# Moving work between engines in the state-space stage: mask product to GpSimd, skip term to TensorE, another order on ScalarE and VectorE

## What was changed

- The product of decay and masked B-C (`mix`) is made by POOL, right behind the decayed x of the tile before, and no longer by DVE.
- The skip is a product on PE: two matmuls per tile of the turned x with a diagonal of D (`skip_diag`, made by POOL ahead of the stage), added into the same PSUM bank as the output part. POOL's `x_skip` and DVE's addition of it are gone.
- POOL makes the triangle of tile i + 2 at the head of tile i's turn, and PE sums its segments ahead of the turn of y.
- ACT takes `seed` ahead of the copy of the turned y, and `tanh` behind `tail`, but in the last tile right behind the decay. The convolution parts have a PSUM bank each, and x and C of a group have two buffers each.
- DVE takes the three taps behind the gate product, and all four `silu` ahead of the output additions (one in the third tile, three in the fourth).
- `front` has 10 matmuls on zeros instead of 26 between groups.

```diff
...
+        skip_diag = part(2 * P).rearrange("p (q c) -> p q c", q=2)
+        conv_c = [expert_in[0:NS, 1536:2048], rows[0:NS, 2 * DI:4 * DI]]
+        conv_x = [expert_in[:, 0:1024].rearrange("p (q n) -> p q n", q=2), part(1024).rearrange("p (q n) -> p q n", q=2)]
...
 
         def conv_bank(g, q):
-            return q if g is FIRST else 5
+            return q if g is FIRST else 4 + q
...
 
                 if g is not FIRST:
                     on_chunk(pe, g, "m_rows", 3)
-                    pe.wait_ge(S("m_conv_seed"), g * NQ + (NQ + q))
-                    pe.sem_inc(S("seen"), 1)
+                    if q == 2:
+                        pe.wait_ge(S("m_cb_masked"), g + 1)
                 _, c0, w = PARTS[q]
...
                 on_chunk(pe, g, "m_rows", i + 2)
                 for q in range(2):
-                    pe.transpose(ps[:, 4 + i % 2, q * P:(q + 1) * P], conv_out[:, q, i * P:(i + 1) * P], ident[:, :])
+                    pe.transpose(ps[:, 4 + i % 2, q * P:(q + 1) * P], conv_x[(g + 1) % 2][:, q, i * P:(i + 1) * P],
+                                 ident[:, :])
                 pe.transpose(ps[:, 4 + i % 2, DI:DI + NS], conv_out[0:NS, 2, i * P:(i + 1) * P], ident[0:NS, 0:NS])\
                     .then_inc(S("m_turned"), 1)
...
-                warm(pe, 6, 42 if g is FIRST else 26)
+                    pe.wait_ge(S("m_conv_seed"), g * NQ + 2 * NQ)
+                warm(pe, 6, 42 if g is FIRST else 10)
                 turn(g, 0)
                 turn(g, 1)
                 pe.wait_ge(S("m_conv"), g * 4 + (4 + 4))
                 for i in range(4):
                     mm = pe.matmul(ps[:, 6, i * P:(i + 1) * P], conv_out[0:NS, 2, i * P:(i + 1) * P],
-                                   conv_out[0:NS, 3, i * P:(i + 1) * P], start=True, stop=True)
+                                   conv_c[(g + 1) % 2][:, i * P:(i + 1) * P], start=True, stop=True)
                 mm.then_inc(S("m_cb"), 1)
                 turn(g, 2)
                 turn(g, 3)
...
+            pe.wait_ge(S("m_diag"), 2)
 
...
                     on_chunk(pe, g, "m_state", i - 1)
                     on_chunk(pe, g, "m_y_sum", i - 2)
-                    pe.matmul(ps[:, i % 2, DI:2 * DI], conv_out[0:NS, 3, i * P:(i + 1) * P], state[:, i % 2, :],
+                    pe.matmul(ps[:, i % 2, DI:2 * DI], conv_c[g % 2][:, i * P:(i + 1) * P], state[:, i % 2, :],
                               start=True, stop=True)
                     on_chunk(pe, g, "m_mix", i)
                     on_chunk(pe, g, "m_x_dt", i)
                     for h in range(NH):
-                        mm = pe.matmul(ps[:, i % 2, h * HD:(h + 1) * HD], mixm[:, i % 2, h * P:(h + 1) * P],
-                                       x_dt[:, i % 2, h * HD:(h + 1) * HD], start=True, stop=True)
+                        pe.matmul(ps[:, i % 2, h * HD:(h + 1) * HD], mixm[:, i % 2, h * P:(h + 1) * P],
+                                  x_dt[:, i % 2, h * HD:(h + 1) * HD], start=False, stop=False, skip_group_check=True)
+                    for q in range(2):
+                        mm = pe.matmul(ps[:, i % 2, q * P:(q + 1) * P], conv_x[g % 2][:, q, i * P:(i + 1) * P],
+                                       skip_diag[:, q, :], start=False, stop=True, skip_group_check=True)
                     mm.then_inc(S("m_y_parts"), 1)
                     on_chunk(pe, g, "m_x_decayed", i)
                     pe.matmul(ps[0:NS, 2, 0:DI], xb_rows[:, i, DI:DI + NS], x_decayed[:, i % 2, :],
                               start=True, stop=True).then_inc(S("m_state_new"), 1)
+                    if not (last and i >= 2):
+                        segsum(g, i + 2)
                     if i >= 1:
                         turn_y(i - 1)
-                    if not last and i < NQ:
-                        conv_in(g, i)
-                    if not (last and i >= 2):
-                        segsum(g, i + 2)
+                    if not last and i < 2:
+                        for q in ((0, 1), (2,))[i]:
+                            conv_in(g, q)
                     if i >= 1:
                         project(i - 1)
...
                     if g is not FIRST:
                         on_chunk(act, g, "m_state_new", i)
-                        on_chunk(act, g, "m_x_skip", i)
+                        on_chunk(act, g, "m_x_decayed", i)
                     act.copy(xb_rows[:, i, :], ps[:, 4 + i % 2, 0:DI + NS]).then_inc(S("m_rows"), 1)
...
                     if not (last and i == 3):
                         decays(g, i + 1)
+                    if not last and i == 3:
+                        tanh(g, 2)
+                    if not last and i < NQ:
+                        seed(g, i)
                     if i >= 1:
                         copy_turned(i - 1)
-                    if not last and i < NQ:
-                        seed(g, i)
-                    if not last and i >= 1:
+                        tail(i - 1)
+                    if not last and i in (1, 2):
                         tanh(g, i - 1)
-                    if i >= 1:
-                        tail(i - 1)
                 if not last:
                     rows(g)
...
 
+            def mix(g, i):
+                pool.wait_ge(S("m_cb_masked"), g + i // 4 + 1)
+                on_chunk(pool, g, "m_decay", i)
+                on_chunk(pool, g, "m_y_parts", i - 2)
+                pool.tensor_tensor(mixm[:, i % 2, :].rearrange("p (h l) -> p h l", h=NH),
+                                  decay[:, i % 2, :].rearrange("p (h l) -> p h l", h=NH),
+                                  cb_masked[:, i % 4, :].unsqueeze(1).to_broadcast([P, NH, P]), ALU.mult)\
+                    .then_inc(S("m_mix"), 1)
+
             def body(g, last):
                 for i in range(4):
+                    if not (last and i >= 2):
+                        tri_times(g, i + 2)
                     on_chunk(pool, g, "m_rows", i)
                     on_chunk(pool, g, "m_y_parts", i - 2)
                     on_chunk(pool, g, "m_x_decayed", i - 2)
                     x3 = xb_rows[:, i, 0:DI].rearrange("p (h d) -> p h d", h=NH)
                     pool.tensor_tensor(x_dt[:, i % 2, :].rearrange("p (h d) -> p h d", h=NH), x3,
                                        heads(g, dts[:, 3, :], i, HD), ALU.mult).then_inc(S("m_x_dt"), 1)
-                    on_chunk(pool, g, "m_y_skip", i - 2)
-                    pool.tensor_tensor(x_skip[:, i % 2, :].rearrange("p (h d) -> p h d", h=NH), x3,
-                                       small_in[:, 2, :].unsqueeze(2).to_broadcast([P, NH, HD]), ALU.mult)\
-                        .then_inc(S("m_x_skip"), 1)
+                    if i == 0:
+                        mix(g, 0)
                     on_chunk(pool, g, "m_x_dt", i)
...
                                        last_row.unsqueeze(2).to_broadcast([P, NH, HD]), ALU.mult)\
                         .then_inc(S("m_x_decayed"), 1)
-                    if not (last and i >= 2):
-                        tri_times(g, i + 2)
+                    if i < 3:
+                        mix(g, i + 1)
                     if i == 1 and g:
...
                 dve.wait_ge(S("m_conv_tanh"), g * NQ + (NQ + at + 1))
                 if g is not FIRST:
-                    if q == 0:
-                        on_chunk(dve, g, "m_turned", 3)
+                    if q == 0 and g:
+                        on_chunk(dve, g - 1, "m_y_parts", 3)
                     if q == 2:
                         dve.wait_ge(S("m_cb"), g + 1)
-                    if q == 3:
-                        on_chunk(dve, g, "m_y_parts", 3)
-                dve.scalar_tensor_tensor(conv_out[0:P if q < 2 else NS, q, :], conv_tanh[rows, at, :], 1.0, conv[rows, at, :],
+                    if q == 3 and g:
+                        on_chunk(dve, g - 1, "m_y_parts", 3)
+                out = conv_x[(g + 1) % 2][:, q, :] if q < 2 else conv_out[0:NS, 2, :] if q == 2 else conv_c[(g + 1) % 2]
+                dve.scalar_tensor_tensor(out, conv_tanh[rows, at, :], 1.0, conv[rows, at, :],
                                          ALU.add, ALU.mult).then_inc(S("m_conv"), 1)
 
             def masked(g):
                 dve.wait_ge(S("m_cb"), g + 2)
+                if g is not FIRST:
+                    on_chunk(dve, g, "m_mix", 3)
                 dve.tensor_tensor(cb_masked[:, :, :], ps[:, 6, :].rearrange("p (i l) -> p i l", i=4),
                                   tri[:, :].unsqueeze(1).to_broadcast([P, 4, P]), ALU.mult)\
...
                     .then_inc(S("m_cb_masked"), 1)
                 dve.wait_ge(S("m_cb_masked"), g + 2)
-
-            def mix(g, i):
-                on_chunk(dve, g, "m_decay", i)
-                on_chunk(dve, g, "m_y_parts", i - 2)
-                dve.tensor_tensor(mixm[:, i % 2, :].rearrange("p (h l) -> p h l", h=NH),
-                                  decay[:, i % 2, :].rearrange("p (h l) -> p h l", h=NH),
```

(50 more changed lines are left out.)

## The computation

```python
z, xBC, dt = split(x @ W_in)                       # 256, 256 + 64 + 64, 4
xBC = silu(conv_b + causal_conv4(xBC, conv_w))
xh, B, C = split(xBC)
dt = softplus(dt + dt_bias); A = -exp(A_log); dA = dt * A
Lmat = exp(segsum(dA))                             # per chunk and head, lower triangle
xdt = xh * dt
Y_diag = einsum('bcln,bcsn,bhcls,bcshp->bclhp', C, B, Lmat, xdt)
states = einsum('bcln,bhcl,bclhp->bchpn', B, exp(A_cum[-1] - A_cum), xdt)
    # scan over the chunks: h -> exp(A_cum[-1]) * h + states, prevs = h before each chunk
Y_off = einsum('bcln,bchpn,bhcl->bclhp', C, prevs, exp(A_cum))
Y = (Y_diag + Y_off + xh * D) * silu(z)            # xh * D is the skip
Y = Y * rsqrt(mean(Y * Y) + EPS) * norm_w
out = (Y @ W_out) @ W_lin + b_lin
```

## The kernel as it stood

| what | value |
|---|---|
| time, median of 3 | 976.23 us (975.41 to 978.28) |
| profiled execution | 979.31 us, its span 977.5 us |
| busy share of the span | PE 92%, PEld 75%, DVE 72%, ACT 59%, POOL 20% |
| first and last state product (L1089) | at 320.1 and 434.6 us |
| granted clock, 317 to 347 us | 0.89 |
| granted clock, 347 to 378 us | 0.99 |
| granted clock, 378 to 409 us | 0.79 |
| granted clock, 409 to 438 us | 0.76 |

### Profiler output for the unedited kernel

One profiled execution on the slowest core, in us unless ns is written; L12 is line 12 of the kernel. 1 busy time (PEld: TensorE's weight loads), 2 busy tenths in 40 slices (PEclk: granted clock), 3 DMA queues, 4 the chain that ended last, 5 costly groups with the idle time before them and its releaser, 6 DMA issues.

```text
span 977.5 us, 15506 instructions
## 1 busy us (share of the span) xinstructions
PE 903.1 (92%) x5615; PEld 736.2 (75%) x5615; DVE 702.2 (72%) x1417; ACT 574.8 (59%) x969; POOL 193.5 (20%) x196
## 2 busy tenths in 40 slices
PE   5998999989989888896999999999989999997898
PEld 4998778869976555555667887777779999973567
DVE  3897699848977886864455677777646889978761
ACT  5886788648746442423015888888645687733330
POOL 3001122000012675642300111220000000017700
PEclk9999999989999897977999999999997999999999
DMA  9940342100000000001002131111000000004001
GB/s 193 213 67 1 103 163 108 44 1 1 1 2 1 1 1 1 1 1 44 1 1 92 43 109 64 65 65 57 1 1 1 1 2 1 1 1 168 1 1 44
DMA packets 29707, 40.75 MB, mean 42 GB/s; under 512 B 4704, under 2 KB 25840, under 8 KB 27312
## 3 DMA queue, kind: packets, MB, share of 16 engines
q1 hardware_dynamic: 21312, 31.38, 9.7%
q0 software_dynamic: 8320, 8.39, 5.2%
HBM read 46.97 MB, written 1.18 MB: 49 GB/s over the span
## 4 chain that ended last, share of the span: by engine, by line
PE 70%; DVE 13%; issue 6%; POOL 5%; ACT 3%; DMA 2%; DVEq 0%; SPq 0%; POOLq 0%; ACTq 0%
PE ps L731 25%; PE ps L457 22%; PE ps L1443 4%; PE ps L323 3%; DMA adjT<-in_adjT 2%; POOL big L1754 2%; PE ps L1682 1%; PE ps L428 1%; DVE big L1293 1%; DVE h_parts L859 1%; DVE stats L273 1%; PE ps L761 1%; PE ps L757 1%; PE ps L1085 1%; PE ps L331 1%
## 5 line engine op out<-in xcount | busy, mean ns | idle before, releaser
L457 PE MATMUL ps<-G,big 128*128 128x129 f32 x2048 | 236.6, 276 | 3.8 <-DVE big L609 3.6
L457 PEld LDWEIGHTS ps<-G,big 128*128 128x128 f32 x2048 | 232.8, 193 | 5.3 <-DVE big L609 5.2
L609 DVE SCALAR_TENSOR_TENSOR big<-big,F,adjT 128x512 f32<-128x512 f32 x256 | 183.7, 747 | 33.9 <-PE ps L457 14.1
L521 ACT ACTIVATE big<-ps,KF 128x512 f32<-128x512 f32 x256 | 158.7, 700 | 25.6 <-DVE big L609 22.1
L731 PE MATMUL ps<-h_parts,w_parts 128*128 128x512 f32 x576 | 163.3, 393 | 3.6 <-DVE h_parts L859 3.5
L731 PE MATMUL ps<-hT_parts,w_parts 128*128 128x512 f32 x576 | 163.2, 394 | 0.0
L859 DVE TENSOR_TENSOR h_parts<-big,h_parts 128x1024 fp32r<-128x1024 f32 x96 | 124.3, 1295 | 49.6 <-ACT h_parts L801 49.5
L796 ACT ACTIVATE big<-ps,b_T 128x512 f32<-128x512 f32 x192 | 131.5, 687 | 38.6 <-PE ps L731 38.6
L731 PEld LDWEIGHTS ps<-h_parts,w_parts 128*128 128x128 f32 x576 | 106.5, 188 | 31.0 <-DVE h_parts L859 5.8
L731 PEld LDWEIGHTS ps<-hT_parts,w_parts 128*128 128x128 f32 x576 | 109.1, 190 | 23.0
L801 ACT CAST h_parts<-big 128x1024 fp32r<-128x1024 f32 x96 | 100.9, 1051 | 4.5 <-ACT big L796 0.3
(11 more groups left out here) (300 smaller groups left out, 1207.0 us busy)
## 6 DMA issues: line engine op xcount, KB each, us to landing
big<-comb_L SPq DMA_DIRECT2D x16, 1024.0 KB, 4.9
adjT<-in_adjT POOLq DMA_DIRECT2D x8, 1024.0 KB, 30.9
expert_in<-in_L_ffn_W SPq DMA_DIRECT2D x16, 256.0 KB, 5.0
adjT<-in_L_hyinT SPq DMA_DIRECT2D x1, 2336.0 KB, 10.0
expert_in<-in_L_ffn_W SPq DMA_DIRECT2D x16, 128.0 KB, 4.5
x<-in_x SPq DMA_DIRECT2D x4, 256.0 KB, 4.6
adjT<-in_L_hyoutT SPq DMA_DIRECT2D x1, 1024.0 KB, 4.9
out<-x SPq DMA_DIRECT2D x4, 256.0 KB, 2.3
```

The costliest lines, as they stand in the source:

```text
L457: mm = pe.matmul(ps[:, b0 + i // 2, i % 2 * VC:(i % 2 + 1) * VC], PR[:, j % SLOTS, i * P:(i + 1) * P], G[:, sign, j, :], start=(j == 0 and ...
L521: act.activation(scaled[:, j % AHEAD, :], ps[:, 6 + k % 2, :], ACT.Identity, bias=0.0, scale=KF[:, sign, j:j + 1]).then_inc(S("scaled"), 1)
L609: dve.scalar_tensor_tensor(PR[:, j % SLOTS, :], scaled[:, j % AHEAD, :], F[:, sign, j:j + 1], adjT[:, j, c * 512:(c + 1) * 512], ALU.min i ...
```

## Measured

The edit cost 0.84% of the run time.

The changed kernel takes 987.46 us (987.39 to 988.16) against 977.25 us before in the same measurement: 1.0084 times the time before, 95% interval 1.0059 to 1.0109. It is slower where 10 us less had been forecast: the two medians lie 10.2 us apart, the ratio makes it 8.2 us, and the spans of the two profiled executions, 977.5 and 985.6 us, differ by 8.1 us.

What follows compares the result with a forecast made beforehand. DVE's queue was taken to set the pace within a group of the tile loop: 13 us gained in three groups, less 3 us lost in the last, leaves 10, so 976.2 - 10 = 966 us, range 956 to 980.

Steps and rivals of the forecast that it cites:

- That DVE's queue sets the pace within a group: Tile loop: DVE, busy 27.00 of 31 us, not PE, sets the pace; 4.4 us back in each of three groups, 13 us.
- That POOL's load stays: POOL in the tile loop: gives up the skip, 22.4 us, and takes 16 mask products, 21.6 us, so its load stays.
- That PE's skip product costs 0.71 us per tile: PE, two fp32 products per tile: 0.71 us each tile, slack within groups, about 3 us lost in the last group.
- That the gap of 15.5 us between groups shortens: Between groups, last output product to next group's first: SiLUs ready earlier give part of the 4.4 us per group.
- The strongest way to the other side: POOL's chain: PE waits for its mask product, 0.45 plus 0.71 us in 16 tiles, 18.6 against 13 us; 982 us; slower 0.19.

## Looking back

### Why the prediction was wrong

The forecast was 966 us, the time is 987.46 us against 977.25 before: 0.84% slower by the ratio (interval 0.59 to 1.09%) where 1% faster was expected.

The main cause is the product of decay and mask on POOL. With that product alone put back on DVE, and all the rest of the change kept, the kernel took 0.9926 of the time before (0.9898 to 0.9954) instead of 1.0084: some 15 us of 977. It is not that the product comes late from POOL: PE's output matmuls waited 0.7 us for it in the whole loop, as little as they had waited for DVE's before the change (0.8 us). With the product on DVE and an equal one, read by nobody, run on POOL in the same place, the time was 1.0112 (1.0077 to 1.0147), and PE waited 0.5 us for POOL there. What costs is POOL working at the moment in which DVE runs its three taps: three taps took 2.55 us in the second group with the product on DVE, 3.80 us in the changed kernel and 4.23 us beside the idle product. DVE takes its instructions in order, so the addition of the state stands behind them, and PE, which needs the state for the next tile, waited 2.78 us in the changed kernel (1.08 us with the product on DVE, 3.79 us beside the idle product).

Not all of the 15 us can be followed instruction by instruction. Where the two kernels ran at about the same granted clock, in the tiles of the second and third group, POOL's product costs 2.4 us per group (19.6 against 17.2 us, 21.1 against 18.8), which for three groups makes an estimated 7 us. The rest lies in stretches that ran at a lower clock in the profile of the changed kernel, such as the first group's tiles, 21.5 us at 0.83 against 16.1 us at 1.00. That moving the product from POOL to DVE gives the 15 us back is measured; how the clock came to differ is not shown.

The Trainium skill, page "SBUF — State Buffer", section "Who interferes with whom", says that "A DVE instruction with two SBUF inputs contends with a GpSimd instruction that reads SBUF". The traces agree: the taps, with two SBUF inputs, take 0.74 us each at the least and 1.64 us at the most in the changed kernel, and the additions that read one input from PSUM took 0.40 to 0.43 us before the change, after it, with the product on DVE and beside the idle product.

Point by point:

- **That DVE's queue sets the pace within a group, so that three quarters of what it is freed of comes back, 4.4 us per group and 13 us in all.** This is the step that failed. Nothing came back: the three groups got longer by 4.8, 2.5 and 1.2 us. DVE was freed of the mask product, 16.7 us, and the skip addition, 6.8 us, but its busy time fell by only 13.8 us, as instructions that stayed with it were stretched beside POOL (a tap from 877 to 1041 ns on average), a cost that the forecast put at nothing. And its wait for PE's output parts rose from 2.6 to 23.6 us. DVE and PE take turns: PE needs the state from DVE, DVE needs the tile's output from PE, and the mask product lay in the time between, in which DVE has nothing else to do: put back on DVE, where it takes 12.3 us, it left a wait of 9.4 us. With the product left out altogether the kernel took 0.9999 of the time before, no less than with DVE doing it. A queue that is busy for 27 of 31 us looked like the limit, but not every piece of it lay on the path.
- **That POOL's load stays, as it gives up the skip and takes the mask product.** Right as a sum, POOL is busy for 193.5 us in both kernels. But the sum says nothing of when. In the second group the mask product started at 364.53 us, inside three taps that ran from 362.99 to 366.79.
- **That PE's skip product costs 0.71 us per tile, about 3 us in the last group.** In the last tile it is seen, 4.28 us from one output product to the next where it was 3.78, but with the skip left out altogether the time stayed at 1.0084 (1.0054 to 1.0115). No cost of it could be measured, within some 3 us of noise.
- **That the gap of 15.5 us between groups shortens, as the SiLUs are ready earlier.** They are, 5.6 us behind the group's last output product instead of 8.9, but the gap was 16.2 us. The granted clock over it was 0.68, against 0.83 before, and PE was busy for 14.5 of the 16.2 us. With the product back on DVE the same gap was 13.2 us at 0.87. PE had waited 2.78 us just ahead of the slow gap and 1.08 us ahead of the fast one, but beside the idle product it had waited 3.79 us and the gap took 13.9 us at 0.82. So that the wait lowered the clock is not shown.
- **The strongest way to the other side: that PE waits for the mask product at the end of POOL's chain, 982 us.** The right instruction for the wrong reason, and too small: 6 us more than before, where the ratio makes it 8. PE waited 0.7 us for that product in all.
- **Not priced in the forecast:** the segment sums ahead of the projection on PE. With them alone put back behind it the time was 1.0043 (1.0015 to 1.0070), probably 4 us better, and the taps' waits for the seeded convolution fell from 9.4 to 5.9 us.

The Trainium skill, page "Perfetto Trace Analysis", section "Optimizing Scalar/DVE Operations", warns that moving work between DVE and GpSimd might not help, since they share a read port. Here it did harm: 1.0084 with the product on GpSimd (POOL) against 0.9926 with it on DVE.

Left open: why the kernel without any mask product (0.9965 to 1.0032) is not as fast as the one with the product on DVE, where the differences in PE's clock come from, and how much of the loss each stretched instruction makes. The kernel with POOL's triangles left out took 0.9987 (0.9948 to 1.0026), which says that POOL's other 128x512 products cost too, but the execution that was profiled took 990.6 us, 9.5 us above that kernel's median, and cannot show which instructions gained.

### What to carry to other kernels

Before work is moved from DVE to POOL, look up in the timeline what DVE runs at the moment at which the moved instruction will start, and price those instructions at their stretched length, not POOL's total. Work that fills a wait of the engine that has it is free there: ask what ended the idle time around it before counting its busy time as a gain. An idle copy of the moved instruction, read by nobody, tells contention from lateness in one run, if the trace also shows that nobody waits longer for the other work of its engine.

### What the runs showed of the hardware

Either of the two engines can be held up by the other, and the one that is held up can wait for several instructions. In the kernel before, POOL's skip product, 0.61 us where it is alone, started inside a row of DVE instructions with two SBUF inputs and ended only when DVE came to one that reads PSUM (L1350). The timeline of the kernel before:

```profile
361.18 0.73 DVE L1293 SCALAR_TENSOR_TENSOR big<-big,conv_w 128x512 f32<-128x512 f32 x1
361.33 4.64 POOL L1217 TENSOR_TENSOR big<-big,small_in 128x256 f32<-128x256 f32 x1 [2.35 <-DVE rows L1366]
...
365.09 0.41 DVE L1345 TENSOR_TENSOR big<-big,carry 64x256 f32<-64x256 f32 x1
365.43 0.41 DVE L1350 TENSOR_TENSOR rows<-ps,carry 128x256 f32<-128x256 f32 x1
```

POOL's instruction took 4.64 us, and DVE's taps beside it ran at their clean 0.73 us. Five microseconds earlier, in the same kernel, it was DVE that lost: its mask product, 0.67 us where it is alone, took 1.52 us beside POOL's triangle.

```profile
356.48 1.48 POOL L1204 TENSOR_TENSOR G<-tri,dts 128x512 f32<-128x512 f32 x1
...
356.99 1.52 DVE L1320 TENSOR_TENSOR big<-G,big 128x512 f32<-128x512 f32 x1
```

So the two engines already held each other up before the change: DVE's mask products took 1051 ns on average there, and its longest tap 1.52 us. The change gave POOL long products back to back beside the taps, 1.72 and 1.49 us in the second group, and the taps, which stand on the path, lost more: 1041 ns on average instead of 877, the longest 1.64 us.
